# First attention and first expert stage in one block, with the last sequences' rest among the expert units

### What is the reference?

```python
x = x + 0.5 * ffn0(layernorm(x))        # one 128x128 map and a low-rank correction
x = x + attn0(layernorm(x))             # 16 heads of 8; each head keeps 102 of 256 keys
x = x + 0.5 * ffn0(layernorm(x))
x = x + 0.5 * moe(layernorm(x))         # 32 experts of width 64, top 8 by sigmoid, and a shared one
x = x + attn1(layernorm(x))             # full attention, queries and keys without a bias
x = x + 0.5 * moe(layernorm(x))
```

### Which lines change?

The block of the first attention and the block of the first expert stage become one. The steps of the first attention end with the last sequence; what is left of the last four sequences (the second linear map, and the last sequence's gather and norm) is spread over the units of the first 512 tokens, one piece at a unit. The rest's normalised rows get other buffers, so that they don't meet the expert stage's. The routing of the first 512 tokens (logits, best eight, sums, weights) is done up to a step sooner on all engines. Waits that the block's end gave are written out: for the statistics of the next tokens, for the last update, for the last gather. `w_parts` moves to the end of its tensor, and its two halves change places. Beside that, in the second attention, the high and low parts of queries and keys are made by one unbiased instruction each on ScalarE and VectorE, in place of two with a bias.

```diff
+            def ffn_rows(row):
+                at = TPB * (row % 2)
+                return first_tiles[:, at:at + TPB, :] if row >= BATCH - 3 else xn[:, row % 2, TPB:2 * TPB, :]
...
                 if cur:
                     pe_av(pe, c, 0)
+                if c == BATCH - 2:
+                    pe_logits(pe, 0)
+                if c == BATCH - 1:
+                    pe_weights(pe, 0)
...
-                if c == BATCH - 2:
-                    pe_logits(pe, 0)
-                if c == BATCH:
-                    pe_weights(pe, 0)
                 scores(3)
...
                 exps(1)
+                if c == BATCH - 1:
+                    act_weights(act, 0)
...
-                if c == BATCH:
-                    act.wait_ge(s_ks2, 8 * BATCH)
-                    act_weights(act, 0)
...
                 reduces(0)
+                if c == BATCH - 1:
+                    for step in (dve_inverse, dve_weights):
+                        step(dve, 0)
...
                 if old:
-                    norm(o)
-                if c == BATCH - 1:
-                    dve_sums(dve, 0)
+                    norm(dve, o)
+                if c == BATCH - 2:
+                    for step in (dve_logits, dve_best, dve_strike):
+                        step(dve, 0)
                 reduces(2)
...
                 if c == BATCH - 2:
-                    for step in (dve_logits, dve_best, dve_strike):
-                        step(dve, 0)
-                if c == BATCH - 1:
-                    for step in (dve_inverse, dve_weights):
-                        step(dve, 0)
-
-            steps = range(-2, BATCH + 4)
...
+                    dve_sums(dve, 0)
+
+            steps = range(-2, BATCH)
+            last = BATCH - 1
+
+            def kept_pe(pe):
...
+                for c in steps:
+                    pe_step(pe, c)
+                pe_av(pe, last, 3)
+
+            def tail_pe(pe, k):
+                if k == 1:
+                    pe_ffn(pe, last - 3)
+                elif k == 2:
+                    pe.wait_ge(s_xup, BATCH + last - 2)
+                    pe_gather(pe, last)
+                elif k == 3:
+                    pe.wait_ge(s_knorm, BATCH)
+                    pe_ffn_rows(pe, last - 2)
+                elif k == 4:
+                    pe_ffn(pe, last - 2)
+                elif k == 6:
+                    pe.wait_ge(s_xup, BATCH + last - 1)
+                    pe_ffn_rows(pe, last - 1)
+                elif k == 8:
+                    pe_ffn(pe, last - 1)
+                elif k == 10:
+                    pe.wait_ge(s_xup, BATCH + last)
+                    pe_ffn_rows(pe, last)
+                elif k == 12:
+                    pe_ffn(pe, last)
...
+            def tail_act(act, k):
+                if k == 3:
+                    copy_ffn_rows(act, last - 2)
+                elif k == 7:
+                    copy_ffn_rows(act, last - 1)
+                elif k == 11:
+                    copy_ffn_rows(act, last)
...
+            def tail_dve(dve, k):
+                if k == 1:
+                    ffn_update(dve, last - 3)
+                elif k == 2:
+                    ffn_stats(dve, last - 3)
+                    norm(dve, last)
+                elif k == 3:
+                    ffn_moments(dve, last - 3)
+                elif k == 4:
+                    ffn_update(dve, last - 2)
+                    row_stats(dve, last)
+                elif k == 5:
+                    ffn_stats(dve, last - 2)
+                    row_moments(dve, last)
+                elif k == 6:
+                    ffn_moments(dve, last - 2)
+                elif k == 8:
+                    ffn_update(dve, last - 1)
+                elif k == 9:
+                    ffn_stats(dve, last - 1)
+                elif k == 10:
+                    ffn_moments(dve, last - 1)
+                elif k == 12:
+                    ffn_update(dve, last)
+                elif k == 13:
+                    ffn_stats(dve, last)
+                elif k == 14:
+                    ffn_moments(dve, last)
...
+            def tail_pool(pool, k):
+                if k == 3:
+                    add_attention(pool, last)
+                    out_roots(pool, last - 3)
+                elif k == 6:
+                    mid_roots(pool, last)
+                    apply_ffn(pool, last)
+                elif k == 7:
+                    out_roots(pool, last - 2)
+                elif k == 11:
+                    out_roots(pool, last - 1)
+                elif k == 15:
+                    out_roots(pool, last)
...
@@ second attention
-                for i in range(2):
-                    last = nc.scalar.activation(qk_nat[:, 0, i, :], PS[:, SIDE, i * SEQ:(i + 1) * SEQ],
-                                                ACT.Identity, bias=a_qk_bias[:, layer, i:i + 1])
-                last.then_inc(s_hi, 1)
+                nc.scalar.copy(qk_nat[:, 0, :, :].rearrange("p i q -> p (i q)"), PS[:, SIDE, :]).then_inc(s_hi, 1)
...
-                for i in range(2):
-                    last = nc.vector.scalar_tensor_tensor(
-                        qk_nat[:, 1, i, :], PS[:, SIDE, i * SEQ:(i + 1) * SEQ], a_qk_bias[:, layer, i:i + 1],
-                        qk_nat[:, 0, i, :], ALU.add, ALU.subtract)
-                last.then_inc(s_lo, 1)
+                nc.vector.tensor_tensor(qk_nat[:, 1, :, :].rearrange("p i q -> p (i q)"), PS[:, SIDE, :],
+                                        qk_nat[:, 0, :, :].rearrange("p i q -> p (i q)"), ALU.subtract).then_inc(s_lo, 1)
@@ experts, at the end of each unit k of each engine
+                    if not has_old:
+                        tail_pe(pe, k)
...
+                    if turn == 0 and c == 1:
+                        pe.wait_ge(s_xup, 2 * BATCH)
...
+            def experts_dve(dve):
+                dve.wait_ge(s_rstd, rows_known(1))
+                if turn == 0:
+                    dve.wait_ge(s_xnT_ps, 2 * BATCH)
+                    dve.wait_ge(s_fT_ps, BATCH - 4)
+                apply_wide(dve, nc.vector, 1, xn[:, 1], m0)
+                run(lambda *a: dve_step(dve, *a))
...
         front()
-        kept_attention()
-        experts(0)
+        kept, kept_tail = kept_attention()
+        first = experts(0, kept_tail)
+        with nc.Block() as block:
+            @block.tensor
+            def _(pe):
+                kept[0](pe)
+                first[0](pe)
...
         attention()
-        experts(1)
+        second = experts(1, (no_tail,) * 4)
```

More of the change, by code:

```diff
@@ L173, in program, with part_of @@
         hid_lo = stacks[:, 0:(RING + 1) * WIDE].rearrange("p (r q) -> p r q", r=RING + 1)
-        w_parts = stacks[:, (RING + 1) * WIDE:(RING + 3) * WIDE].rearrange("p (i q) -> p i q", i=2)
+        w_parts = stacks[:, 4 * GROUPS * SEQ - 2 * WIDE:4 * GROUPS * SEQ].rearrange("p (i q) -> p i q", i=2)
+        def part_of(g):
+            return w_parts[:, 1 - g % 2, :]
         downT = z[:].rearrange("p h k -> p (h k)")
@@ L463, in act_weights @@
             nc.scalar.copy(wT[:, g % 2, :], PS[0:EXPERTS, X_BANK, :]).then_inc(s_wT32, 1)
-            nc.scalar.copy(w_parts[:, g % 2, :], PS[:, X_BANK, :]).then_inc(s_wT, 1)
+            nc.scalar.copy(part_of(g), PS[:, X_BANK, :]).then_inc(s_wT, 1)
         def spread_weights(sp, g):
@@ L931, in pe_ffn_rows @@
                 for t in range(TPB):
-                    last = nc.tensor.transpose(PS[:, SIDE, t * P:(t + 1) * P], xn[:, row % 2, TPB + t, :], ident[:])
+                    last = nc.tensor.transpose(PS[:, SIDE, t * P:(t + 1) * P], ffn_rows(row)[:, t, :], ident[:])
                 last.then_inc(s_fT_ps, 1)
@@ L1143, in dve_query_low, with norm, row_stats, row_moments @@
                                                qk_nat[:, 0, 0, :], ALU.add, ALU.subtract).then_inc(s_qlo, 1)
+            def norm(dve, row):
+                dve.wait_ge(s_koT, row + 1)
+                nc.vector.reciprocal(rec[:], sums_ps[:, :, 2 * HD:2 * HD + 2]).then_inc(s_krec, 1)
+                wait(dve, s_att0, row - 1)
+                dve.wait_ge(s_krec, row + 1)
+                nc.vector.tensor_tensor(att[:, row % 2, :, :].rearrange("p t (g w d) -> p (t g) w d", w=2, d=HD),
+                                        sums_ps[:, :, 0:2 * HD].rearrange("p g (w d) -> p g w d", w=2),
+                                        rec[:].unsqueeze(3).broadcast_to([P, HEADS, 2, HD]),
+                                        ALU.mult).then_inc(s_knorm, 1)
+            def row_stats(dve, row):
+                dve.wait_ge(s_att0, row + 1)
+                for t in range(TPB):
+                    last = nc.vector.bn_stats(bnst[:, row % 2 * TPB + t, :], X[:, row * TPB + t, :])
+                last.then_inc(s_kbn, 1)
+            def row_moments(dve, row):
+                dve.wait_ge(s_kbn, row + 1)
+                for t in range(TPB):
+                    last = nc.vector.bn_aggr(moments[:, row * TPB + t, :], bnst[:, row % 2 * TPB + t, :])
+                last.then_inc(s_mid[0], 1)
```

(255 more changed lines are left out.)

### What does the profiler show before the change?

The page is one execution under the profiler, slowest core; times in us unless marked ns, Lnnn a source line. Parts: engine busy times, 40 slices in busy tenths (PEclk is TensorE's granted clock), DMA queues, the critical chain, the costliest instruction groups (busy, mean ns, idle before and its releaser), DMA issues. The chain is left out here.

```text
span 1146.1 us, 23989 instructions
## 1 busy us (share of the span) xinstructions
PE 1019.7 (89%) x8851; PEld 513.5 (45%) x8851; DVE 885.8 (77%) x1975; ACT 750.6 (65%) x1250; POOL 570.8 (50%) x721
## 2 busy tenths in 40 slices
PE   6938899997799999999967899999869999999998
PEld 4515455554344444444423444444434444444443
DVE  7667888885677887778847898888847777788775
ACT  3756777773466666666636888888856666666664
POOL 5751456654567666776531011122015666766664
PEclk9958999996899999999977999999989999999999
DMA  7000000000774457644600000000025676556761
GB/s 249 2 1 2 2 3 3 3 2 4 147 149 99 94 108 150 138 96 94 121 0 2 2 2 2 2 1 2 2 61 108 132 158 131 110 110 127 159 143 34
DMA packets 46260, 78.95 MB, mean 69 GB/s; under 512 B 4697, under 2 KB 11553, under 8 KB 45761
## 3 DMA queue, kind: packets, MB, share of 16 engines
q1 hardware_dynamic: 46144, 77.42, 31.6%
HBM read 74.26 MB, written 3.15 MB: 68 GB/s over the span
## 5 line engine op out<-in xcount | busy, mean ns | idle before, releaser
L1953 POOL TENSOR_TENSOR stacks<-hid,hid_hi 128x512 f16<-128x512 f32 x256 | 295.2, 1158 | 205.1 <-ACT hid_hi L1869 205.1
L1879 ACT ACTIVATE PS<-PS,m_bg 128x512 f32<-128x512 f32 x256 | 169.0, 660 | 162.0 <-PE PS L1807 161.6
L1910 DVE TENSOR_TENSOR probs<-PS,w_wide 128x512 f32<-128x512 f32 x256 | 176.0, 687 | 92.5 <-ACT PS L1879 91.3
L1915 DVE SCALAR_TENSOR_TENSOR hid<-PS,m_bu,probs 128x512 f32<-128x512 f32 x256 | 192.3, 751 | 9.0
L1651 DVE TENSOR_REDUCE mz<-PS 128x2 f16<-128x512 f32 x256 | 165.3, 691 | 33.4 <-PE PS L1402 30.6
L1869 ACT CAST hid_hi<-hid 128x512 f16<-128x512 f32 (+1 forms) x272 | 165.8, 610 | 26.5 <-DVE hid L1915 25.9
L1582 ACT ACTIVATE probs<-PS 128x1024 f32<-128x1024 f32 x128 | 131.4, 1027 | 25.9 <-PE PS L1394 25.3
L332 POOL TENSOR_TENSOR var_eps<-moments,epsilon 128x2 f32<-128x2 f32 (+1 forms) x88 | 17.2, 196 | 211.4 <-DVE moments L1686 190.5
L1805 PE MATMUL PS<-x_hi,wg_hi 128*128 128x512 f16 x272 | 104.0, 383 | 10.6 <-PEq L1722 4.7
L1821 PE MATMUL PS<-hid_hi,wd_hi 128*128 128x512 f16 x256 | 97.2, 380 | 8.4 <-POOL stacks L1953 8.4
L1806 PE MATMUL PS<-x_lo,wg_hi 128*128 128x512 f16 x272 | 103.9, 382 | 0.0
(11 more groups left out here) (235 smaller groups left out, 1982.3 us busy)
## 6 DMA issues: line engine op xcount, KB each, us to landing
w_wide<-w_scratch SPq DMA_DIRECT2D x128, 512.0 KB, 12.2
out_dram<-X SPq DMA_DIRECT2D x8, 256.0 KB, 17.0
w_wide<-wg_dram SPq DMA_DIRECT2D x1, 1088.0 KB, 7.1
w_wide<-wu_dram SPq DMA_DIRECT2D x1, 1088.0 KB, 9.2
w_wide<-wd_dram SPq DMA_DIRECT2D x1, 1088.0 KB, 9.7
w_scratch<-wT SPq DMA_DIRECT2D x16, 64.0 KB, 1.6
X<-x_dram SPq DMA_DIRECT2D x1, 768.0 KB, 5.2
sel<-sel_dram SPq DMA_DIRECT2D x1, 512.0 KB, 4.1
```

The costliest lines, as they stand in the source:

```text
L1879: nc.scalar.activation(gate_shared if k == 0 else gate, gate, ACT.Silu, bias=m_bg[0:m, e:e + 1], scale=1.0 / WS).then_inc(s_silu, 1)
L1910: nc.vector.tensor_tensor(gw[:, r, :], PS[:, (cp + k) % 2, :], w_wide[:, cp, k - 1, :], ALU.mult).then_inc(s_gw, 1)
L1915: nc.vector.scalar_tensor_tensor(hid[:, r, :], PS[:, 2 + (cp + k) % 2, :], m_bu[:, e:e + 1], gw[:, r, :], ALU.add, ALU.mult).then_inc(s_hi ...
L1953: nc.gpsimd.tensor_tensor(hid_lo[:, r, :], hid[:, r, :], hid_hi[:, r, :], ALU.subtract).then_inc(s_hlo, 1)
```

### How long did it take before?

| what | us |
|---|---|
| median of 3 runs | 1153.05 |
| lowest and highest | 1146.71, 1155.77 |
| the profiled execution, its own time | 1147.92 |
| its span in the trace | 1146.1 |
| TensorE busy in the span | 1019.7 |
| VectorE busy | 885.8 |
| ScalarE busy | 750.6 |
| GpSimd busy | 570.8 |

### What was expected?

TensorE waits where the change acts; the expert stage behind it is TensorE-bound. Start 15.7 less 8 for moved steps, less 0.5 for routing, gives 7 us; the merge 4: 1153 - 7 - 4 = 1142 us, range 1133 to 1151.

### What happened to the run time?

Change in run time: -1.1%.

| what | before | after |
|---|---|---|
| median, us | 1152.97 (4 runs) | 1137.97 (4 runs) |
| lowest and highest, us | 1146.71, 1155.77 | 1134.24, 1139.11 |
| span of the profiled execution, us | 1146.1 | 1136.2 |

The ratio is 0.9891, with a 95% interval of 0.9865 to 0.9917; the two medians of the table alone would give 0.9870. The kernel before ran 25 times more beside the first four experiments, with a median of 1149.21 us (1146.69 to 1155.57); against that the kernel after is 11.2 us faster, against the first four runs 15.0 us. The kernel after itself has only the four runs of the table, which lie up to 4.9 us apart, so a microsecond or two between it and a kernel of the experiments says little.

What follows compares the result with a forecast made beforehand.

Steps and rivals of the forecast that it cites:

- The main cause: Between last attention product (278.05 us) and first expert matmul (294.75 us): TensorE waits in a chain, clock 0.50.
- The first step that missed: End of first attention: first expert unit starts near 279 us, 15.7 us sooner, less 0.5 for routing in attention steps.
- The second: First 17 expert units: moved steps add 5 us TensorE work and 3 us stalls; block 34.7 to about 43 us.
- The third: Second attention: one merged copy saves some 0.4 us on ScalarE, 0.25 on VectorE per sequence; 4 us over 16 sequences.
- The chance of more than 1%: Whole kernel: faster by over 1% at 0.45, within 1% at 0.50, slower at 0.05.

Runs made afterwards that it cites:

- the first four experiments: Kernel after without merged instructions, 1139.39 us; kernel before with merge alone, 1147.95; kernel after with rest in a row, 1148.07; kernel after with routing late, 1144.6.

### Why was the prediction right in its sum and wrong in three terms?

The prediction was 1142 us (1133 to 1151); the kernel took 1137.97 us, a ratio of 0.9891 (0.9865 to 0.9917) to the kernel before.

**The main cause: a chain of small steps that TensorE waited through now runs behind the expert units.** In the kernel before, 16.70 us lay between the last attention product (ending at 278.05 us) and the first expert matmul (294.75 us), with TensorE busy for 9.72 us at a granted clock of 0.50. In the kernel after that gap is nil, and the pieces of the chain cost the first block of 512 tokens 3.11 us (37.84 us in place of 34.73). With the same block, routing and merge, but the pieces in a row ahead of the units, the chain was back with 13.66 us and the kernel took 1148.07 us, 10.1 us more than the kernel after. The kernel before with the merged instructions alone took 1147.95 us, so the joined block gains nothing unless the pieces are spread. Of the gap's 16.70 us TensorE waited for 6.98 and worked for 9.72 at the slow clock; spreading the pieces saves on both, and no run separates the two. The prediction named this cause.

**The first step that missed: where the units start.** Their start was to come 15.7 us sooner, with about 1 us of routing transposes already taken off, less 0.5 us for other routing in the attention steps: 15.2 us. Counted from the 15th exponential of the first attention, where both traces do the same work, the first expert matmul comes 13.67 us sooner (157.74 and 144.07 us). The routing in the last steps was priced at 1.5 us and cost 3.10: the queue in front of the transposes was not in the sum. The affinities stood behind other work in GpSimd's queue, and TensorE waited 1.74 us for what follows from them. With the affinities moved forward in that queue TensorE's wait was 0.41 us, and in that one execution the last steps were 2.0 us shorter. The price is worth paying: with the routing put back, the last steps were 3.5 us shorter, but VectorE waited 6.69 us for the spread weights and the kernel took 1144.6 us, 6.6 us more than the kernel after.

**The second: what the pieces cost among the units.** 8 us were forecast, 5 of work on TensorE and 3 of stalls; 3.11 us were measured. TensorE's busy time in the first block grew by 3.3 us, and its only wait there, 1.4 us for the next tokens' low part, had been 1.8 us before. VectorE makes that low part, and the pieces made TensorE wait for it no longer, though VectorE was busy 30.63 of 37.84 us: each wait that they brought into TensorE's order came a unit or more behind the work that it waited for. A part of the price is hidden by the clock, 0.98 in place of 0.96 in that block (some 0.7 us, an estimate from the two). The pieces also ran at the fast clock: a pair of the second linear map's matmuls took 0.64 to 0.80 us in the gap and 0.38 to 0.44 us among the units. The Trainium skill, "TensorE: Matmul & The Clock Gate", in the section "Wait — 56ns, not 53.3ns?", gives 426.7 ns from start to start for a matmul of 512 columns at the slow clock and 215.7 ns at the fast one. The trace agrees: the first two expert gaps are 0.40 and 0.43 us (matmuls at 284.15, 284.55 and 284.98 us), and those of the next unit are 0.21 and 0.22 us (285.87, 286.08, 286.30).

**The third: the merged instructions.** One instruction in place of two was to save some 0.4 us on ScalarE and 0.25 us on VectorE for each sequence, and half to two thirds were to show, 4 us in all. By the mean durations that looks right (two of 506 ns against one of 619, two of 475 ns against one of 680). But two in a row overlap: 28 of them kept ScalarE busy for 12.2 us and VectorE for 12.1, 0.87 and 0.86 us for a pair, so the merge saves only 0.25 and 0.18 us. The sum of 4 us fits ScalarE's 0.4 us alone; half to two thirds of both would be 5 to 7 us. What showed was 0.18 us for each sequence, as much as VectorE saves: ScalarE comes to these instructions every 14.43 us, in place of every 14.61. The second attention became 2.5 us shorter. Alone the merge gave 1147.95 us, a ratio of 0.999 (0.9974 to 1.0005).

**Why the sum held.** The start was valued 1.5 us too high (15.7 less 0.5, against 13.67), the pieces 5 us too dear, the merge 1.5 us too high. The mechanism was right; that the sum came so near is in part luck, as 3 us too much stood against 5 us too little. From the traces the two parts give 10.56 + 2.5 = 13.1 us, against the 11 us forecast. The medians give 15.0 us against the first four runs of the kernel before, and 11.2 us against 25 later ones, whose median was 1149.21 us. The chance of more than 1% was put at 0.45, under the 0.50 of a time within 1%; the ratio lies just past that bound, and its interval contains it.

### What carries over to other kernels?

Where one stage ends in a chain of small dependent steps and the next is bound by TensorE, put the chain's pieces among the next stage's units, each a unit or more behind what it waits for: here 16.7 us of chain became 3.1 us of the next stage. Ask then what the next stage needs first, and start that sooner; here the spread weights, without which 6.6 us of the gain were lost. When a short chain is moved forward, read the queue of every engine that it passes: an operation of 0.30 us on GpSimd stood behind other work, held two other engines and cost 2 us. And where two instructions are merged into one, take their price from the busy time of the pair and not from the mean duration, since they can overlap.

### What did the runs show of the hardware that was not expected?

Executions of the same instructions drift apart by the clock that they are granted. Up to the 15th exponential of the first attention all kernels do the same work, yet it started at 137.01 us in the kernel before and at 140.08 us in the kernel after. The first exponential was 0.65 us apart already (100.21 and 100.86 us). From the second to the twelfth the two took the same time, 25.96 and 25.97 us, both at a clock of 1.00. The rest was lost in two stretches in which TensorE was busy all the time at a lower clock: from the first exponential to the second 4.37 us at a mean of 0.58 in place of 3.20 at 1.00, and from the twelfth to the fourteenth 6.89 us at 0.75 in place of 5.66 at 1.00. The kernel before with the merge alone, which can't differ there, took 4.36 us at 0.58 and 6.89 us at 0.75 too, and came to the 15th at 140.00 us. Ahead of that, from 80 to 100 us, TensorE had been busy for 13.4 to 14.6 of 20 us in these three. Why the clock fell in two of them and not in the third is not shown. Of a change of 13 us the 3.07 us are a quarter, so two traces should be laid on each other behind such a stretch.
